# Expert loop of a gated attention and expert kernel: the first register loads of TensorE moved ahead of the first turns, and three result planes fetched one group at a time

## The chip, the core and the metric

The kernel runs on one core of a Trainium2 chip. The engines of a core work side by side and wait for each other through semaphores: TensorE (PE, matrix products), VectorE (DVE), ScalarE (ACT), GpSimd (POOL) and SyncE (SP, which here issues nearly all plain DMAs). The metric is the device time of one launch in microseconds; lower is better. Times given as positions (1820.73) count from the start of the profiled execution.

## What is computed

Four gated layers act in turn on x, which has 16 sequences of 128 tokens with 256 features. The change touches only the last one, a layer with 16 experts of which each token uses four. Cut to what matters:

```python
x2 = rmsnorm(hid, ln2_w).reshape(-1, h)                 # 2048 tokens x 256
top_w, top_i = jax.lax.top_k(softmax(x2 @ gate_w.T), 4) # four experts a token
wfull = sum over the four of one_hot(top_i, 16) * top_w / sum(top_w)
gu = jnp.einsum('th,eih->tei', x2, w1)                  # gate and value, 2 x 176 an expert
act = silu(gu[..., :176]) * gu[..., 176:]
down = jnp.einsum('tei,ehi->teh', act, w2)
routed = jnp.einsum('te,teh->th', wfull, down)
shared = silu(sg) * su @ sh_down_w.T
x = x + jnp.tanh(g_ffn[1]) * (hid + (routed + shared))
```

## The kernel before

The last layer sorts the (token, expert) pairs by expert and pads each expert's run to tiles of 128 rows, 79 tiles in all. POOL gathers a tile's rows from DRAM (tensor `token_rows`) with an indirect DMA, and scatters the tile's results back to DRAM (tensor `slot_results`) with another. A token's four results go to four **planes** of 2048 rows there, plane by plane in the order of its experts.

**The start of the loop.** While the last units of the shared expert run, PE does `turn_ahead`: it turns (transposes) the rows of tiles 0 to 2 with two products each (line 3256). Then comes `last_down`, the twelve products of the last shared unit, and then the loop of `tensor`. The loop's first step `gates_and_values(0)` waits until the weights of all 16 experts have been split into a high and a low part, then loads 32 registers with two instructions (line 3275): where in SBUF the weights of the experts of tiles 0 to 15 start. Then its products run. The same two loads come again for tiles 16, 32, 48 and 64.

ACT, after `turn_ahead` has given it the first turned tile, rounds that tile (`round_x(0)`, line 3219) and only then splits the last six experts (`last_highs`, line 2540); the last of these also waits until `last_down` is done. DVE subtracts to get the low parts (`last_lows`, line 2545), and that is what PE waits for.

**The tile loop.** In each turn PE does the gate and value products of tile i, the down products of tile i-4, turns the hidden tile i-2 and turns the rows of tile i+3. ACT applies Silu, copies results and rounds; DVE multiplies and subtracts. POOL alternates scatters and gathers in program order.

**The planes.** SP runs ahead of the end of the loop. `until` holds, for the last four experts, how many scatters must have landed before all rows of a plane are there: plane 3 first, then 2, 1 and 0. For each plane SP waits for the four scatter semaphores `sent`, then issues four loads of 512 KB, one for each **group** of four sequences (`load_plane`, line 3161), from `slot_results` into SBUF, with a semaphore `planes_in` for each of the 16 loads.

**The end.** After its last tile DVE adds the planes of groups 0, 1 and most of 2 to x, group by group and in each group from plane 3 to plane 0 (line 3380), each add waiting for its own load. PE and ACT sum the rest (group 3 and the last sequence of group 2) in PSUM. SP then stores four groups of the output (line 3174) in order.

Of the kernel before, what the change touches and what calls it, by code (L numbers as in the profile page):

```python
# [54 lines left out]
def after(eng, sem, value):  # L55

    if not (isinstance(value, int) and value <= 0):
        eng.wait_ge(sem, value)
# [1529 lines left out]
EXPERTS, EXPERT_HID, SHARED_HID, TOPK = 16, 176, 352, 4  # L1588
QHD = 192
HALF_HID = EXPERT_HID // 2  # L1590
W_COLS = KT * 2 * EXPERT_HID
D_COLS = 2 * DIM
# [871 lines left out]
PLANES = 4  # L2464
# [636 lines left out]
def routed_experts(nc, stack, x_sb, ident, first, big, sort, before, slots, results, out):  # L3101
# [32 lines left out]
    planes_in = [s.sem(f"planes_in{n}_{k}") for n in range(GROUPS) for k in range(PLANES)]  # L3134
# [4 lines left out]
    NT = SLOT_TILES  # L3139
    BATCH_LOAD = 16  # L3140
# [3 lines left out]
    at_gu, at_d = {}, {}  # L3144

    def hT_of(t):
        return turn_ps[(t + 2) % 3][0:HALF_HID, 0:2, :]
# [7 lines left out]
    def all_sent(eng):  # L3155
        for k in range(Y_BUFS):
            eng.wait_ge(sent[k], 16 * len(range(k, NT, Y_BUFS)))

    def load_plane(eng, n, k):
        a = PLANE * k + GT * n  # L3160
        eng.dma_start(pl[PLANES * n + k], results[a:a + GT, :].rearrange("(p b) c -> p b c", b=GB))\
           .then_inc(planes_in[PLANES * n + k], 16)


    def sync(sp):
        def store(n):
            b = slice(GB * n, GB * n + GB)
            if n < GROUPS - 1:
                sp.wait_ge(added, PLANES * (n + 1))
            if n == GROUPS - 2:  # L3170
                sp.wait_ge(summed, 1)
            if n == GROUPS - 1:
                sp.wait_ge(summed, len(SUMS))
            sp.dma_start(out[b].rearrange("b p n -> p b n"), x_sb[:, b, :]).then_inc(stored, 16)

        sp.wait_ge(sort.acc_psum, sort.units)
        for g_ in range(GROUPS):
            after(sp, x_kept, g_)
            sp.dma_start(x0[:, :, :], before[GB * g_:GB * g_ + GB].rearrange("b p n -> p b n")).then_inc(ld_x0, 16)
        sp.wait_ge(x_kept, GROUPS)  # L3180
        sp.wait_ge(sort.table_own, sort.tables_made)
        until = [sp.value_load(first.until[0:1, j, k:k + 1], min_val=16 * GB, max_val=16 * (NT // Y_BUFS + 1))
                 for j in range(PLANES) for k in range(Y_BUFS)]
        for j in range(PLANES):
            for k in range(Y_BUFS):
                sp.wait_ge(sent[k], until[Y_BUFS * j + k])
            for n in range(GROUPS):
                load_plane(sp, n, PLANES - 1 - j)
        for n in range(GROUPS):
            store(n)  # L3190
        all_sent(sp)
        sp.wait_ge(stored, 16 * GROUPS)
# [59 lines left out]
    def turn_x(pe, t):  # L3252
        first.fetched(pe, t)
        after(pe, x_lo, t - 2)
        for k in range(KT):
            mm = pe.transpose(xT_of(t)[:, k, :], xg(t)[:, P * k:P * k + P], ident[:, :])  # L3256
        mm.then_inc(xT_psum, 1)

    def turn_ahead(pe):
        pe.wait_ge(sort.ids_ready, 1)  # L3260
        pe.wait_ge(sort.silu_ready, sort.units - 1)
        for t in range(AHEAD):
            turn_x(pe, t)

    def tensor(pe):
        def gates_and_values(t):
            if t == 0:
                pe.wait_ge(sort.table_own, sort.tables_made)
                pe.wait_ge(sort.hid_lo, sort.units)
                pe.wait_ge(first.w_lo, LOWERED)  # L3270
                pe.wait_ge(first.w_last, EXPERTS - LOWERED)
            if t % BATCH_LOAD == 0:
                n = min(BATCH_LOAD, NT - t)
                for row, table, top in ((0, at_gu, 2 * W_COLS), (1, at_d, D_COLS)):
                    _, got = nc.values_load_multi_w_load_instructions(
                        first.etab[0:1, row, t:t + n], engines=(mybir.EngineType.PE,), min_val=0,
                        max_val=top * (EXPERTS - 1),
                        skip_runtime_bounds_check_because="a count of at most fifteen ends times the block width")
                    for k in range(n):
                        table[t + k] = got[k]  # L3280
            pe.wait_ge(x_lo, t + 1)
            after(pe, hid_ready, t - 2)
            v, p, n = at_gu[t], t % 3, 2 * EXPERT_HID
            for kt in range(KT):
                h = big[:, ds(v + n * kt, n)]
                l = big[:, ds(v + (W_COLS + n * kt), n)]
                pe.matmul(gu_ps[p][:, 0:n], xh[:, p, kt, :], h, start=(kt == 0), stop=False)  # L3287
                pe.matmul(gu_ps[p][:, 0:n], xh[:, p, kt, :], l, start=False, stop=False)  # L3288
                mm = pe.matmul(gu_ps[p][:, 0:n], xl[:, p, kt, :], h, start=False, stop=(kt == KT - 1))  # L3289
            mm.then_inc(gu_psum, 1)  # L3290

        def turn_h(t):
            pe.wait_ge(hid_ready, t + 1)
            after(pe, hT_ready, t - 2)
            pe.wait_ge(x_lo, min(t + 3, NT))
            for k in range(2):
                mm = pe.transpose(hT_of(t)[:, k, :], hid[:, t % 3, HALF_HID * k:HALF_HID * k + HALF_HID],
                                  ident[:, :])
            mm.then_inc(hT_psum, 1)

        def down(t):
            pe.wait_ge(hT_ready, t + 1)
            after(pe, y_copied, t - 1)
            if t == 0:
                pe.wait_ge(first.ld_d, 16)
                pe.wait_ge(sort.x_added, GROUPS)
            for k in range(2):
                mm = pe.matmul(y_ps[t % 2][:, 0:DIM], hT[:, t % 3, k, :], first.down[:, ds(at_d[t] + DIM * k, DIM)],  # L3308
                               start=(k == 0), stop=(k == 1))
            mm.then_inc(y_psum, 1)  # L3310

        for i in range(NT + 4):
            if 0 <= i < NT:
                gates_and_values(i)
            if 0 <= i - 4 < NT:
                down(i - 4)
            if 0 <= i - 2 < NT:
                turn_h(i - 2)
            if i + 3 < NT:
                turn_x(pe, i + 3)  # L3320
        pe.wait_ge(hid_ready, NT)
        pe.wait_ge(x_lo, NT)
        pe.wait_ge(x_kept, GROUPS)
        for b, w, bank in SUMS:
            pe.matmul(bank[:, 0:DIM * w], ident[:, :], x_sb[:, b:b + w, :], start=True, stop=False)
        for j in range(PLANES):
            k = PLANES - 1 - j
            pe.wait_ge(planes_in[PLANES * (GROUPS - 2) + k], 16)
            pe.wait_ge(planes_in[PLANES * (GROUPS - 1) + k], 16)
            for b, w, bank in SUMS:  # L3330
                part = pl[PLANES * (b // GB) + k][:, b % GB:b % GB + w, :]
                mm = pe.matmul(bank[:, 0:DIM * w], ident[:, :], part, start=False, stop=(j == PLANES - 1))
                if j == PLANES - 1:
                    mm.then_inc(sum_psum, 1)
# [47 lines left out]

    loop = ExpertLoop()
    loop.sync, loop.gpsimd, loop.tensor, loop.scalar, loop.vector = sync, gpsimd, tensor, scalar, vector
    loop.turn_ahead, loop.round_x, loop.pick_weight, loop.rest_x, loop.ahead = turn_ahead, round_x, pick_weight, rest_x, AHEAD
    return loop


def expert_layer(nc, res, early, expert_w, expert_d, consts, slots, results, filled, gate, before, out):

    x_sb, ident = res["x"], res["ident"]
    with ExitStack() as middle:
        m = Scope(nc, middle, "w")
        m.sb("all", [P, EXPERTS * 2 * W_COLS], F32R)
        first = ExpertWeights(nc, middle, expert_w, expert_d)
        sort = sort_and_share(nc, middle, x_sb, ident, first, early, consts, gate, slots, filled)
        loop = routed_experts(nc, middle, x_sb, ident, first, early.big, sort, before, slots, results, out)
        with nc.Block() as block:

# [178 lines left out]
```

## Time and profile before

| | us |
|---|---|
| median of 3 runs | 1878.21 |
| range of these runs | 1876.43 to 1879.74 |
| the profiled execution's own time | 1884.78 |
| span of the profiled execution, first to last instruction | 1883.0 |

The profiled execution took 6.6 us longer than the median run. Its span is what the positions below are measured in; another 1.8 us lie around the span. The last layer takes about the last 350 us, its tile loop about 225 of them.

### The profile page before, as it was taken

The page shows a single profiled execution, that of the slowest core. Times are in us where ns is not written, and L with a number is a line of the kernel's source. Part 1 is how long each engine was busy: PE and PEld are TensorE (multiplying, and loading weights), DVE is VectorE, ACT ScalarE, POOL GpSimd, SP SyncE. Part 2 cuts the span into 40 slices and gives each one's busy share as a digit, 9 for nine tenths or more (in the row PEclk, how much of TensorE's full clock was granted, in tenths as well). Part 3 has the DMA queues.
Part 4 walks back from the last instruction along what each step waited for, and adds up shares of the span by engine and source line. Part 5 has one row for each costly group of instructions (what it writes and reads, how often), then busy time and mean ns, then how long its engine had stood idle before and what let it go on. Part 6 is the DMA issues. An engine that isn't in the chain of part 4 may idle for free. (4 is left out here: it accounts for less than half of the span.)

```text
span 1883.0 us, 34343 instructions
## 1 busy us (share of the span) xinstructions
PE 1723.8 (92%) x11722; PEld 1448.1 (77%) x11722; DVE 1150.6 (61%) x2605; ACT 979.7 (52%) x2535; POOL 518.1 (28%) x570
## 2 busy tenths in 40 slices
PE   7999996897699999999999999999999987698886
PEld 6666663655588888888888888888888886588774
DVE  6689883897655656556566655555555658533334
ACT  2588874586254454445555545454454437344442
POOL 4133321253411111111122111111111212656663
PEclk7799995898899999999999999999999988899999
DMA  4111121202100100100100021001000033423346
GB/s 150 58 36 36 36 81 37 112 2 93 49 13 1 46 12 12 35 12 12 35 23 23 12 60 35 12 13 35 1 12 1 1 79 117 135 78 110 99 137 216
DMA packets 48915, 97.39 MB, mean 52 GB/s; under 512 B 7466, under 2 KB 29146, under 8 KB 47764
## 3 DMA queue, kind: packets, MB, share of 16 engines
q1 hardware_dynamic: 40023, 72.44, 12.7%
q0 software_dynamic: 7584, 21.37, 3.9%
q8 instruction: 103, 1.69, 0.4%
q10 hardware_dynamic: 1144, 1.40, 0.2%
q14 instruction: 61, 0.50, 0.1%
HBM read 73.85 MB, written 20.97 MB: 50 GB/s over the span
## 5 line engine op out<-in xcount | busy, mean ns | idle before, releaser
L2050 POOL TENSOR_TENSOR hold_wq<-hold_wq,ca_rsum 128x512 f32<-128x512 f32 x128 | 133.3, 1042 | 815.1 <-DVE ca_rsum L2290 815.1
L1906 ACT ACTIVATE hold_wq<-hold_wq,ca_nb,c_rqs 128x128 f32<-128x128 f32 x256 | 123.3, 483 | 227.2 <-DVE ca_nb L2285 227.2
L1906 ACT ACTIVATE hold_wq<-hold_wq,ca_nb,ca_evens 128x128 f32<-128x128 f32 x256 | 123.3, 483 | 226.7 <-DVE ca_nb L2285 226.7
L712 DVE TENSOR_REDUCE a_mx<-a_s 128x2 f32<-128x512 f32 x256 | 164.8, 681 | 43.5 <-PE a_s L584 40.7
L503 ACT ACTIVATE a_prob<-a_s 128x512 f32<-128x512 f32 x256 | 146.9, 601 | 62.1 <-PE a_s L604 61.0
L2066 PE MATMUL ca_qk<-early_x,ca_wqkv_h 128*128 128x512 f32 x384 | 161.5, 421 | 11.3 <-DVE ca_wqkv_l L2235 11.3
L2068 PE MATMUL ca_qk<-early_x,ca_wqkv_l 128*128 128x512 f32 x384 | 152.3, 397 | 0.0
L2067 PE MATMUL ca_qk<-early_x,ca_wqkv_h 128*128 128x512 f32 x384 | 151.7, 395 | 0.0
L2187 PE MATMUL ca_acc<-ca_wo_h,ca_oT_h 128*128 128x256 f32 x512 | 145.1, 283 | 0.1
L2189 PE MATMUL ca_acc<-ca_wo_h,ca_oT_l 128*128 128x256 f32 x512 | 144.4, 282 | 0.0
L2188 PE MATMUL ca_acc<-ca_wo_l,ca_oT_h 128*128 128x256 f32 x512 | 144.4, 282 | 0.0
L2109 PE MATMUL ca_s<-ca_qk 128*128 128x128 f32 x1024 | 135.7, 275 | 7.6 <-issue 7.6
L2128 PE MATMUL ca_oT<-hold_wq,ca_values 128*128 128x128 f32 x1024 | 135.4, 275 | 0.1
L2109 PEld LDWEIGHTS ca_s<-ca_qk 128*128 128x128 f32 x1024 | 125.7, 192 | 9.4 <-issue 9.2
L2290 DVE RECIPROCAL ca_rsum<-ca_sums 128x4 f32<-128x4 f32 x128 | 22.8, 178 | 168.0 <-ACT hold_wq L1906 168.0
L2128 PEld LDWEIGHTS ca_oT<-hold_wq,ca_values 128*128 128x128 f32 x1024 | 124.4, 192 | 0.2 <-issue 0.2
L2280 DVE TENSOR_TENSOR hold_wq<-ca_s,hold_wk 128x512 f32<-128x512 f32 x128 | 88.0, 688 | 54.5 <-PE ca_s L2109 53.8
L604 PE MATMUL a_s<-a_qs,a_ks 32*128 32x256 f32 x512 | 100.3, 355 | 10.0 <-ACT a_prob L503 8.7
L2297 DVE SCALAR_TENSOR_TENSOR ca_oT_l<-ca_oT,ca_bv,ca_oT_h 128x512 fp32r<-128x512 f32 x64 | 48.1, 751 | 92.6 <-ACT ca_oT_h L1920 92.6
L3308 PE MATMUL e_acc<-mw_down,t_hTs 88*128 x316 | 85.9, 395 | 19.2 <-ACT t_hTs L3236 11.4
L2187 PEld LDWEIGHTS ca_acc<-ca_wo_h,ca_oT_h 128*128 128x128 f32 x512 | 97.3, 190 | 5.7 <-DVE ca_oT_l L2299 0.4
L2188 PEld LDWEIGHTS ca_acc<-ca_wo_l,ca_oT_h 128*128 128x128 f32 x512 | 97.1, 190 | 4.9
(491 smaller groups left out, 4890.5 us busy)
## 6 DMA issues: line engine op xcount, KB each, us to landing
early_big<-slot_results SPq DMA_DIRECT2D x16, 512.0 KB, 6.8
mw_raw<-in_d_expert_w SPq DMA_DIRECT2D x12, 352.0 KB, 4.3
a_heads<-a_osb SPq DMA_DIRECT2D x124, 32.0 KB
a_wraw<-a_heads SPq DMA_DIRECT2D x31, 128.0 KB, 2.1
mw_down<-in_d_expert_d SPq DMA_DIRECT2D x1, 2816.0 KB
token_rows<-early_rows SPq DMA_DIRECT2D x1, 2176.0 KB
hold_wk<-in_c_wkT SPq DMA_DIRECT2D x1, 2064.0 KB
hold_wq<-in_c_wqT SPq DMA_DIRECT2D x1, 2064.0 KB
```

The costliest lines, as they stand in the source:

```text
L503: act.activation(prob[:, w % PR, :, :], s2_bank(w)[:, :, :], ACT.Exp, scale=1.0 / A_ROOT)\
L712: dve.tensor_reduce(mx[:, b % 2, :, h], s1_bank(b, u)[:, :, :], AX.X, ALU.max)\
L1906: ins = act.activation(prob[:, p, b, :], prob[:, p, b, :], ACT.Exp, bias=nb[:, p, b:b + 1], scale=row_scale[layer][:, r:r + 1], accum_out= ...
L2050: pool.tensor_tensor(prob[:, k % 2, :, :], prob[:, k % 2, :, :], rsum[:, k % 2, :].unsqueeze(2).broadcast_to([P, GB, TOKENS]), ALU.mult)\
L2066: pe.matmul(out, ah, bh, start=start, stop=False)
L2067: pe.matmul(out, ah, bl, start=False, stop=False)
L2068: return pe.matmul(out, al, bh, start=False, stop=stop)
L2109: mm = pe.matmul(s_ps[:, b, :], qk[:, p, 0, tok], qk[:, p, 1, tok], start=True, stop=True)
L2128: mm = pe.matmul(oT_ps[:, b, :], v[:, g_ % 2, b, c], pT[:, p, b, :], start=True, stop=True)
L2187: pe.matmul(acc[:, b, :], ah, bh, start=(h == 0 and b % 2 == 0), stop=False, skip_group_check=True)
L2188: pe.matmul(acc[:, b, :], ah, bl, start=False, stop=False, skip_group_check=True)
L2189: mm = pe.matmul(acc[:, b, :], al, bh, start=False, stop=(h == 3), skip_group_check=True)
```

## The change

Two edits. On PE, the wait for the tables and the first pair of register loads move from `gates_and_values(0)` to the start of `turn_ahead`; the later four pairs stay where they were. On SP, for planes 3, 2 and 1 each group's load is followed by a wait until that load has landed; the four loads of plane 0 are issued together as before.

```diff
@@ sync
             for k in range(Y_BUFS):
                 sp.wait_ge(sent[k], until[Y_BUFS * j + k])
             for n in range(GROUPS):
-                load_plane(sp, n, PLANES - 1 - j)
+                k = PLANES - 1 - j
+                load_plane(sp, n, k)
+                if j < PLANES - 1:
+                    sp.wait_ge(planes_in[PLANES * n + k], 16)
@@ tensor
+    def load_ends(t):
+        n = min(BATCH_LOAD, NT - t)
+        for row, table, top in ((0, at_gu, 2 * W_COLS), (1, at_d, D_COLS)):
+            _, got = nc.values_load_multi_w_load_instructions(
+                first.etab[0:1, row, t:t + n], engines=(mybir.EngineType.PE,), min_val=0,
+                max_val=top * (EXPERTS - 1),
...
+            for k in range(n):
+                table[t + k] = got[k]
+
     def turn_ahead(pe):
+        pe.wait_ge(sort.table_own, sort.tables_made)
+        load_ends(0)
         pe.wait_ge(sort.ids_ready, 1)
         pe.wait_ge(sort.silu_ready, sort.units - 1)
         for t in range(AHEAD):
@@ gates_and_values
             if t == 0:
-                pe.wait_ge(sort.table_own, sort.tables_made)
                 pe.wait_ge(sort.hid_lo, sort.units)
                 pe.wait_ge(first.w_lo, LOWERED)
                 pe.wait_ge(first.w_last, EXPERTS - LOWERED)
-            if t % BATCH_LOAD == 0:
-                n = min(BATCH_LOAD, NT - t)
...
+            if t and t % BATCH_LOAD == 0:
+                load_ends(t)
```

On PE, at the end of the shared expert, the order of instructions differs as follows: `TENSOR_LOAD mw_etab` are the register loads, `e_l`, `e_c` and `e_g` the PSUM banks of the first three turned tiles, and the products into `e_acc` behind them are `last_down`.

```order
 L2713 MATMUL e_acc<-early_d_l,hid_h 128x256
 L2714 MATMUL e_acc<-early_d_h,hid_l 128x256
-L3256 MATMUL e_l<-ident,mw_rows 128x128 x2
-L3256 MATMUL e_c<-ident,mw_rows 128x128 x2
-L3256 MATMUL e_g<-ident,mw_rows 128x128 x2
+L3265 TENSOR_LOAD mw_etab x2
+L3259 MATMUL e_l<-ident,mw_rows 128x128 x2
+L3259 MATMUL e_c<-ident,mw_rows 128x128 x2
+L3259 MATMUL e_g<-ident,mw_rows 128x128 x2
 L2711 MATMUL e_acc<-early_d_h,hid_h 128x256
 L2713 MATMUL e_acc<-early_d_l,hid_h 128x256
```

The two loads now stand ahead of the three turns and of `last_down`; the turns are the same, three lines further down in the file.

On SP, this is the end of the queue before: the loads of planes 1 and 0 and the output stores. The four names `t_sent2,t_sent3,b_bb_r,a_vT_blank` are the four `sent` semaphores (two of them are shown under the name that an earlier stage gave the same semaphore).

```order
L3161 DMA early_big_69<-slot_results 128x1024 [waits t_sent2,t_sent3,b_bb_r,a_vT_blank]
L3161 DMA early_big_69<-slot_results 128x1024 x3
L3161 DMA early_big_69<-slot_results 128x1024 [waits t_sent2,t_sent3,b_bb_r,a_vT_blank]
L3161 DMA early_big_69<-slot_results 128x1024 x3
L3174 DMA out_x<-x_sb 128x4x256 [waits t_added] x2
L3174 DMA out_x<-x_sb 128x4x256 [waits t_summed,t_added]
L3174 DMA out_x<-x_sb 128x4x256 [waits t_summed]
```

And this is the same end of SP's queue with the change; `t_planes_in1_1` is the semaphore of group 1, plane 1.

```order
L3161 DMA early_big_69<-slot_results 128x1024 [waits t_sent2,b_bb_r,t_sent3,a_vT_blank,t_planes_in3_2]
L3161 DMA early_big_69<-slot_results 128x1024 [waits t_planes_in0_1]
L3161 DMA early_big_69<-slot_results 128x1024 [waits t_planes_in1_1]
L3161 DMA early_big_69<-slot_results 128x1024 [waits t_planes_in2_1]
L3161 DMA early_big_69<-slot_results 128x1024 [waits t_sent2,b_bb_r,t_sent3,a_vT_blank,t_planes_in3_1]
L3161 DMA early_big_69<-slot_results 128x1024 x3
L3174 DMA out_x<-x_sb 128x4x256 [waits t_added] x2
```

Each load of plane 1 now waits for the load ahead of it, and the first load of plane 0 waits for the last load of plane 1 besides the scatters.

## Rows read from the trace of the kernel before

**Rows 1.** The page's first line.
```profile
span 1883.0 us, 34343 instructions
```
**Rows 2.** Stages: stretch, length, busy us PE PEld DVE ACT POOL, clock, DMA share, GB/s.
```profile
1800.00:1820.00 20.00, 14.08 (x72) 12.33 (x71) 5.18 (x25) 6.63 (x22) 11.35 (x12) 0.83 0.26 82
1820.00:1840.00 20.00, 16.59 (x101) 14.74 (x99) 5.91 (x27) 8.91 (x29) 12.14 (x13) 1.00 0.86 267
```
**Rows 3.** The chain that ended last, at the loop's start: start us, us, what.
```profile
1621.36 0.40 ACT t_xh L3219
...
1630.65 0.90 DVE early_big L2545
1631.56 2.77 issue
1634.33 0.65 PE e_u L3287
```
**Rows 4.** PE's register loads (line 3275): count, nanoseconds min/median/max.
```profile
L3275 PEldq TENSOR_LOAD <-mw_etab x10: 1104/1166/1770, 1631.7 to 1811.6; - x10
```
**Rows 5.** PE's timeline, first product behind later register loads; idle time in brackets.
```profile
1722.13 0.42 PE L3287 MATMUL e_u<-early_big,t_xh 128*128 x1 [1.04 <-issue]
...
1765.95 0.42 PE L3287 MATMUL e_u<-early_big,t_xh 128*128 x1 [0.97 <-issue]
...
1813.62 0.66 PE L3287 MATMUL e_g<-early_big,t_xh 128*128 x1 [2.58 <-issue]
```
**Rows 6.** Timelines of DVE, PE, ACT: last table, first turn, last split.
```profile
1616.51 0.16 DVE L2940 TENSOR_SCALAR mw_until<-e_due 1x16 int32<-1x16 f32 x1
...
1620.01 0.38 PE L3256 MATMUL e_l<-ident,mw_rows 128*128 128x128 f32 x2
...
1629.83 0.79 ACT L2540 ACTIVATE early_big<-mw_raw 128x704 fp32r<-128x704 f32 x1 [4.69 <-DMA a_wraw<-a_heads]
```
**Rows 7.** SP's timeline: first loads of planes 3 to 0, last output store.
```profile
1820.73 1.29 SPq L3161 DMA_DIRECT2D early_big<-slot_results  x3
...
1832.47 2.59 SPq L3161 DMA_DIRECT2D early_big<-slot_results  x4
...
1843.02 1.68 SPq L3161 DMA_DIRECT2D early_big<-slot_results  x3
...
1854.85 2.00 SPq L3161 DMA_DIRECT2D early_big<-slot_results  x3
...
1877.23 0.37 SPq L3174 DMA_DIRECT2D out_x<-x_sb  x1
```
**Rows 8.** Two lone 512 KB loads: issue, packets to 1710.2 and 1766.3.
```profile
1706.79 0.38 SPq L3179 DMA_DIRECT2D mw_raw<-x_before  x1
...
q1 hardware_dynamic: 528, 0.52, 45.3%
...
1762.95 0.36 SPq L3179 DMA_DIRECT2D mw_raw<-x_before  x1
...
q1 hardware_dynamic: 528, 0.52, 51.9%
```
**Rows 9.** Issue to landing: 352 KB loads of 1570 to 1590, then plane loads.
```profile
DMA to landing us min/median/max: 2.9/3.0/3.5
...
DMA to landing us min/median/max: 6.8/6.8/6.8
```
**Rows 10.** DMA queues from 1825 to 1831.1: packets, MB, share of 16 engines.
```profile
q1 hardware_dynamic: 438, 1.57, 65.4%
q0 software_dynamic: 242, 0.70, 34.0%
```
**Rows 11.** Waits after 1800: total us, times, longest.
```profile
PE e_l L3256 <- DMA mw_raw<-token_rows,mw_ids: 8.2, 3, 4.4
```
**Rows 12.** DVE's plane adds: the timeline's merged row, then durations by form.
```profile
1860.13 14.78 DVE L3380 TENSOR_TENSOR x_sb<-x_sb,early_big 128x1024 f32<-128x1024 f32 x12
...
L3380 DVE TENSOR_TENSOR x_sb<-x_sb,early_big x12: 958/1225/1227, 1860.1 to 1874.0; 128x1024 f32<-128x1024 f32 x8, 128x768 f32<-128x768 f32 x4
```

More of the change, by code:

```diff
@@ L3257, in turn_x @@
         mm.then_inc(xT_psum, 1)
+    def load_ends(t):
[4 more added lines that the diff above has]
+                max_val=top * (EXPERTS - 1),
+                skip_runtime_bounds_check_because="a count of at most fifteen ends times the block width")
+            for k in range(n):
+                table[t + k] = got[k]
     def turn_ahead(pe):
+        pe.wait_ge(sort.table_own, sort.tables_made)
+        load_ends(0)
         pe.wait_ge(sort.ids_ready, 1)
@@ L3271, in gates_and_values @@
                 pe.wait_ge(first.w_last, EXPERTS - LOWERED)
-            if t % BATCH_LOAD == 0:
-                n = min(BATCH_LOAD, NT - t)
[L3274 to L3280, printed above, removed]
+            if t and t % BATCH_LOAD == 0:
+                load_ends(t)
             pe.wait_ge(x_lo, t + 1)
```

## The prediction

> **What bounds the kernel now.** I read the page first, for the span [rows 1], then the stages of the last layer [rows 2], the chain of waits at the loop's start [rows 3], and SP's timeline with the DMA traffic at its end [rows 7 to 10]. Everything ahead of 1600 us is untouched, so the question is about two places.
>
> The first is the start of the tile loop. PE's last products of the shared expert begin just after 1620, and its first gate product begins only at 1634.33. What it waits for is DVE: the last low part of an expert's weights ends at 1631.56 [rows 3]. The remaining 2.77 us are marked "issue": nobody is waited for, and PE's own sequencer is at work. Two register loads stand there, at 1.1 to 1.8 us each [rows 4].
>
> The second is the end. The four loads of a plane are issued within some 2 us, at 1820.73, 1832.47, 1843.02 and 1854.85 [rows 7]. While a batch is under way the 16 DMA engines are nearly full: from 1825 to 1831.1 the plane loads (q1) take 65% and POOL's gathers and scatters (q0) 34% of them [rows 10]. The DMA share of the whole stretch from 1820 to 1840 is 0.86, against 0.26 in the 20 us ahead of it [rows 2]. After 1800 PE waits 8.2 us in three places for late gathers [rows 11]. The output then hangs on DVE's twelve adds from 1860.13, 14.78 us without a gap [rows 12], on PE's sums beside them, and on the last store, issued at 1877.23 [rows 7].
>
> **Edit 1, the register loads.** It takes the 2.77 us of "issue" out of the path behind the weights [rows 3] and leaves the handing over of a semaphore, 0.1 us as between DVE's adds (below): 2.67 us off. The loads themselves don't vanish. They now stand ahead of the first turn, and behind that turn stand ACT's rounding, then its six weight splits, then DVE's low parts, which PE waits for: in the rows, the turn at 1620.01, the rounding at 1621.36, the last split at 1629.83 [rows 3, 6]. `last_down`, which the last split waits for, is behind the loads too. So what delays the turn delays the release at 1631.56 by as much.
>
> How much is that? PE's sequencer works ahead of the array, so a load begins while products issued earlier still run. The trace has the same pair of loads in mid-loop: it opened a gap of 1.04 and 0.97 us, and of 2.58 us in one case with longer loads [rows 4, 5]. At the new place twelve products of the unit ahead are queued, as in the loop, and the tables are ready since 1616.67 [rows 6], so the nearest rows are the first two: about 1.0 us late. The bounds are nothing (all covered, gain 2.67) and the whole pair (gain near nothing). I take 2.67 - 1.04 = **1.6 us gained**. The loop behind it runs from PE to ACT to DVE to POOL without a fixed date, so I let the whole shift through: plane 3 can be asked for at 1820.73 - 1.6 = 1819.1.
>
> **Edit 2, the planes.** Nothing is added but waits. What is queued behind each is SP's next load, and behind the twelfth the four loads of plane 0, and behind these the output stores. What it gives: fewer plane packets in front of a gather, so part of the 8.2 us [rows 11] comes back to PE. What it costs: twelve loads in series instead of three batches of four.
>
> The price of one load in series, c, has no row. The nearest are loads of the same size that nothing follows, under the same POOL traffic: the two loads of `x_before`. Issued at 1706.79 and 1762.95, they had moved all of their 0.52 MB by 1710.2 and 1766.3 [rows 8], 3.4 us after the issue; the semaphore comes some tenths later and the next issue follows at once. That makes 3.6 us. Their POOL traffic was a little lighter than that of the last tiles, so I take c = 3.7. The lower bound is the 2.9 to 3.0 us of 352 KB without POOL traffic [rows 9]. Upper bounds are 6.8 us, the landing that the trace tells of a plane load with others about it [rows 9], and about 4.5 us if only POOL traffic slows it: from 1825 the batch moved 1.57 MB in 6.1 us, 2.0 us for each 0.52 MB, on top of some 2 us of start and landing [rows 10].
>
> By rows 8 one load costs 3.6 to 3.7 us. The Trainium skill, "DMA: Bandwidth & Descriptors", section "Anatomy of one DMA", puts a DMA at about 2.0 us fixed plus bytes over 436 GB/s: 3.2 us for this one, and about 6.8 us for four that overlap. The 6.8 us of rows 9 agrees with it for the batch; rows 8 lie above it for a lone load among gathers. With 3.2 in place of 3.7 the sum below would come out 6.5 us lower. The same rule speaks against the edit: a load that is waited for pays its fixed part alone.
>
> Now the sum. Twelve loads at 3.7 us are 44.4 us, so plane 0 is asked for at 1819.1 + 44.4 = 1863.5. Before, it was asked for at 1854.85 [rows 7], so SP is 8.7 us late there: the planes come every 10 to 12 us in the rows, and four loads in series need 14.8. From there to the end:
> - group 0 of plane 0 lands: 3.7
> - DVE adds it, then four adds for group 1 and four for group 2: 5 x 1.225 + 4 x 0.958 = 10.0, and 0.1 between adds (14.78 us against 13.6 busy [rows 12]): 10.8
> - DVE's end to the third store: 0.4; to the fourth: 0.4 (an issue takes 0.37 [rows 7])
> - the last issue to the span's end, as before: 1883.0 - 1877.23 = 5.8
>
> That is 21.1 us, so the span ends at 1863.5 + 21.1 = 1884.6, or **1.6 us later than 1883.0**. Each 0.1 us of c moves it by 1.3 us, since the landing of group 0 counts as a thirteenth load. PE's sums need the last group of plane 0, some 4 us after group 0, and then about 3 us: they are done before DVE. What edit 2 gives to the gathers ends in a wait: DVE reaches its adds some us earlier and stands before group 0 of plane 0.
>
> The profiled execution stands 6.6 us above the median run. I know no reason why the two edits should differ by that, so I add the 1.6 us to the median: 1878.2 + 1.6 = **1879.8 us**. Within 0.2% (3.8 us) a measurement of this kernel can hardly tell a change.
>
> **The rivals.**
> - *Series loads stay slow* (chance 0.38, slower). If gathers and scatters hold each load up to 4.0 us, the sum gives +5.4; at 4.5 us +12, 1890. For it: the batches' own pace under POOL traffic [rows 10]. Against it: rows 8 had POOL traffic too. It decides from c = 3.9 up.
> - *The gathers win* (chance 0.12, faster). With c at 3.2 us or below and the register loads wholly covered, plane 0 is asked for at 1818.1 + 38.4 = 1856.5; the span ends at 1877.1, 6 us off: 1872.3. Then DVE's adds hardly wait, and the 2.67 us of edit 1 and some of the 8.2 us of late gathers show. For it: 2.9 to 3.0 us for 352 KB [rows 9]. Against it: both lone loads among POOL traffic took more [rows 8]. This is also where the skill's figure leads.
> - *Edit 1 doesn't do what it says* (part of the likeliest case): the delay of the turn eats it all, 1.6 us more, 1881.4; the gap of 2.58 us [rows 5] speaks for it; against it, that gap belongs to the longest loads, up to 1.77 us [rows 4].
>
> **How the numbers follow.** The likeliest case, c between 3.3 and 3.9 us, gives -3.6 to +4.2 us and holds 0.50: 1874.6 to 1882.4 for it alone. Slower beyond 0.2% has 0.38, faster beyond it 0.12. The range for 8 in 10 reaches from 1874.5, which leaves out most of the fast case, to 1889.5, which takes c to about 4.45; beyond it lies c towards 6.8.
>
> **What would show it.** In the changed profile: PE's first gate product 0.1 us behind the last low part, not 2.8, and that low part itself about 1 us later than 1631.56. On SP sixteen plane loads of which twelve stand 3.5 to 4 us apart without a break, and plane 0 asked for near 1863. On DVE three adds, a wait for plane 0 of group 0, then nine adds in a row. PE's waits for late gathers well below 8.2 us. The prediction is wrong if SP is idle between planes (loads faster than the tiles make them), if DVE doesn't wait there, or if the twelve loads are much more than 3.9 us apart.

## The result, and the profile after

The changed kernel takes 1887.78 us in the median of 13 runs (1885.01 to 1891.65), against 1880.18 us for the kernel before in runs beside it (1874.70 to 1886.52). The ratio is **1.0045, with an interval of 1.0033 to 1.0056**: about 8 us slower. That is inside the range, but it is not the case that I held likeliest (no change that can be told, +1.6 us). It is the rival *Series loads stay slow*.

The first line of the page after stands against 1883.0 us in [rows 1]:

```profile
span 1889.9 us, 34343 instructions
```

SP's timeline after answers to [rows 7]. The windows show the first load of planes 3, 2 and 1 (their second to fourth loads are left out), the four loads of plane 0 and the last two stores:

```profile
1818.66 0.34 SPq L3161 DMA_DIRECT2D early_big<-slot_results  x1
...
1836.64 0.32 SPq L3161 DMA_DIRECT2D early_big<-slot_results  x1
...
1853.96 0.32 SPq L3161 DMA_DIRECT2D early_big<-slot_results  x1
...
1868.29 1.97 SPq L3161 DMA_DIRECT2D early_big<-slot_results  x4
...
1882.59 0.93 SPq L3174 DMA_DIRECT2D out_x<-x_sb  x2
```

Plane 3 is asked for 2.07 us earlier than before, plane 0 is asked for 13.4 us later. Twelve loads in series took 1868.29 - 1818.66 = 49.6 us, 4.14 us each, counted from one issue to the next. They are not alike: the first eight take 35.3 us, 4.41 each; the last four, after DVE is through with the tiles, 14.3 us, 3.58 each. The DMA queues of these two stretches (packets, MB, share of 16 engines), first 1818.7 to 1854, then 1854 to 1868.3:

```profile
q1 hardware_dynamic: 1152, 4.19, 36.9%
q0 software_dynamic: 973, 2.74, 29.5%
...
q1 hardware_dynamic: 576, 2.10, 44.2%
q0 software_dynamic: 275, 0.73, 13.4%
```

q0 is POOL's gathers and scatters: 29.5% of the engines beside the slow loads, 13.4% beside the faster ones. DVE's timeline shows where the time goes; it answers to [rows 12]:

```profile
1853.48 2.55 DVE L3387 TENSOR_TENSOR x_sb<-x_sb,early_big 128x1024 f32<-128x1024 f32 x2
1857.66 1.23 DVE L3387 TENSOR_TENSOR x_sb<-x_sb,early_big 128x1024 f32<-128x1024 f32 x1 [1.63 <-DMA early_big<-slot_results]
1871.77 10.79 DVE L3387 TENSOR_TENSOR x_sb<-x_sb,early_big 128x1024 f32<-128x1024 f32 x9 [12.88 <-DMA early_big<-slot_results]
```

DVE reaches its adds 6.65 us earlier than in [rows 12], stands 12.88 us before group 0 of plane 0 and then has nine adds left. The waits after 1800 (total us, times, longest) say the same, with the gathers' side of it against the 8.2 us of [rows 11]:

```profile
DVE x_sb L3387 <- DMA early_big<-slot_results: 14.5, 2, 12.9
...
PE e_l L3259 <- DMA mw_raw<-token_rows,mw_ids: 3.9, 2, 2.3
```

At the loop's start, PE's, ACT's and again PE's timeline: the first turn, the rounding that waits for it, the first gate product. They answer to [rows 3, 6]:

```profile
1619.44 0.41 PE L3259 MATMUL e_l<-ident,mw_rows 128*128 128x128 f32 x2 [1.02 <-issue]
...
1628.24 0.38 ACT L3222 ACTIVATE t_xh<-e_l 128x256 fp32r<-128x256 f32 x1 [6.48 <-remote]
...
1634.58 0.65 PE L3294 MATMUL e_u<-early_big,t_xh 128*128 x1 [9.11 <-DVE early_big L2545]
```

The 2.77 us of "issue" behind the weights are gone: the first gate product now follows DVE's last low part, 0.34 us behind it. The loads opened a gap of 1.02 us ahead of the turn, as taken. But ACT's rounding begins 8.8 us behind the turn, where it was 1.35 us before, and the first gate product stands at 1634.58 instead of 1634.33.

### The profile page after: what moved, and what is told of

Same layout as the page of the kernel before. It is cut to its first block and busy times, and to the rows that moved or that the text cites. A ratio compares the mean times of both kernels' runs of the same rounds, so it can differ in the third digit from the quotient of the medians.

```text
span 1889.9 us, 34343 instructions
## 1 busy us (share of the span) xinstructions
PE 1731.9 (92%) x11722; PEld 1453.3 (77%) x11722; DVE 1150.2 (61%) x2605; ACT 979.1 (52%) x2535; POOL 517.3 (27%) x570
```

## The experiments

**Each edit by itself.** First the register loads ahead of the turns, with the planes in batches:

```diff
     def turn_ahead(pe):
+        pe.wait_ge(sort.table_own, sort.tables_made)
+        load_ends(0)
```

> The kernel before with edit 1 alone: the first pair of register loads ahead of the first turns, planes in batches of four. Theory A (the whole loss is the price of loads in series): no loss here; ratio 0.999 to 1.0005, that is between 2 us gained and 1 us lost, and plane 3 asked for 0 to 2 us earlier than in the kernel before. Theory B (the delay of the turn comes through to the weights and to the whole loop, and is part of the loss): 2 to 4 us slower, ratio 1.001 to 1.002. What the prediction's step says: 1.6 us gained, ratio 0.9991.

Measured: 0.9997, interval 0.9981 to 1.0012. Then the planes alone:

```diff
                 load_plane(sp, n, k)
+                if j < PLANES - 1:
+                    sp.wait_ge(planes_in[PLANES * n + k], 16)
```

> The kernel before with edit 2 alone: planes 3, 2 and 1 one group at a time, register loads where they were. Theory A: the whole loss stands here, +8 to +10 us, ratio 1.0043 to 1.0053, with twelve loads of about 4.1 us each and plane 0 asked for some 13 to 15 us later than in the kernel before. Theory B: only a part of it, +4 to +6 us, ratio 1.002 to 1.003, loads of 3.7 us.

Measured: 1.0059, interval 1.0038 to 1.0080 (6 runs, where the others have 12), loads of 4.10 us in the mean, plane 0 asked for 49.2 us behind plane 3. The ratio is a little above what theory A said, and the interval holds it. The whole loss stands in the second edit; theory B falls. DVE waits there as in the changed kernel:

```profile
1868.62 10.79 DVE L3383 TENSOR_TENSOR x_sb<-x_sb,early_big 128x1024 f32<-128x1024 f32 x9 [12.59 <-DMA early_big<-slot_results]
```

**How much may be in series.** Planes 3 and 2 alone one group at a time, as a diff against the edit just shown:

```diff
-                if j < PLANES - 1:
+                if j < 2:
```

> The kernel before with planes 3 and 2 one group at a time, planes 1 and 0 in batches of four. Theory A (there is a slack of some 36 us from plane 3 to plane 0, and only what goes beyond it costs): eight loads at 4.4 us are 35 us, plane 1 asked for near 1855 after plane 3 at about 1820, plane 0 some 2 us behind it; group 0 of plane 0 lands 1 to 4 us late; +0 to +4 us, ratio 1.000 to 1.002. Rival (each load in series costs its share of the loss wherever it stands, eight twelfths of it): +5 to +6 us, ratio 1.0027 to 1.0033.

Measured: 1.0007, interval 0.9993 to 1.0021: theory A. Eight loads took 35.2 us, 4.40 each; plane 1 was asked for 35.2 us behind plane 3 and plane 0 2 us after that. DVE stood 6.2 us before plane 0:

```profile
1865.33 10.79 DVE L3383 TENSOR_TENSOR x_sb<-x_sb,early_big 128x1024 f32<-128x1024 f32 x9 [6.21 <-DMA early_big<-slot_results]
```

So the loss isn't shared out over the loads: it is what goes beyond the slack that the tile loop leaves. The table below has the account.

**What a wait costs, and what the bytes cost.** Two loads under way at any time:

```diff
+                m = GROUPS * j + n
+                if 2 <= m < GROUPS * (PLANES - 1):
+                    sp.wait_ge(planes_in[...load m - 2...], 16)
                 load_plane(sp, n, PLANES - 1 - j)
```

> The kernel before with at most two plane loads under way in planes 3, 2 and 1: each of these loads waits until the last but one has landed; plane 0 in one batch without a further wait. Theory A (a load in series pays its fixed part alone): two loads overlap their fixed parts, a load comes every 2.6 to 3.0 us, a plane in 10.4 to 12 us, which is the pace at which the tiles make planes; ratio 0.998 to 1.002 (-4 to +4 us). Rival (POOL's gathers and scatters hold every load, whatever stands beside it): a load every 3.5 us or more, plane 0 asked for 6 us or more later than before; ratio 1.003 and up.

Measured: 0.9996, interval 0.9982 to 1.0010. Plane 0 was asked for 31.2 us behind plane 3, and DVE did not wait for it: theory A, and the rival is out. And two loads, then a wait for both:

```diff
                 load_plane(sp, n, k)
+                if j < PLANES - 1 and n % 2:
+                    sp.wait_ge(planes_in[PLANES * (n - 1) + k], 16)
+                    sp.wait_ge(planes_in[PLANES * n + k], 16)
```

> The kernel before with planes 3, 2 and 1 loaded two groups at a time: two loads issued together, then a wait until both have landed. It splits the 4.1 us of one load in series into a part that is paid once a wait and a part for the bytes. Theory A (start and landing are paid once a wait, some 2 us, and each load's own traffic is some 2 us): a pair takes 5.5 to 6.3 us, six pairs 33 to 38 us, plane 0 asked for at the time of the kernel before or up to 3 us later; ratio 0.999 to 1.0015. Rival (the traffic of POOL holds every load for its 4.1 us): a pair takes 7.5 to 8.3 us, and the loss is that of twelve loads in series, ratio 1.003 to 1.005.

Measured: 0.9998, interval 0.9983 to 1.0012; six pairs in 38.0 us, 6.34 each, from 1809.51 to 1847.52:

```profile
1809.51 0.82 SPq L3161 DMA_DIRECT2D early_big<-slot_results  x2
...
1847.52 1.96 SPq L3161 DMA_DIRECT2D early_big<-slot_results  x4
```

So a pair costs far less than twice a load, and the rival (7.5 to 8.3 us a pair) is out; 6.34 lies at the upper end of theory A. How the price splits depends on the load that the pair is held against. Against 4.12 us, the mean of the two runs in series, the second load of a pair adds 6.34 - 4.12 = 2.2 us, and 1.9 us are paid once a wait. But the pairs ran almost wholly beside the tiles, and the loads that did so took 4.4 us: then the second load adds 1.9 us, and 2.5 us are paid once a wait. The Trainium skill, "DMA: Bandwidth & Descriptors", section "Anatomy of one DMA", gives about 2.0 us fixed for a transfer that GpSimd issues; these loads are issued by SyncE, and their 1.9 to 2.5 us lie near it. Its 436 GB/s would give an estimate of 1.2 us for the bytes, where these runs have 1.9 to 2.2, with POOL's transfers beside.

Put together, in us of each profile (the first add is where DVE leaves the tile loop):

| | plane 3 to plane 0 asked for | plane 3 to DVE's first add | DVE's wait for plane 0 | ratio |
|---|---|---|---|---|
| before | 34.1 | 39.4 | 0 | |
| loads early, batches | 31.6 | 38.9 | 0 | 0.9997 |
| by twos | 31.2 | 36.0 | 0 | 0.9996 |
| pairs in series | 38.0 | 35.6 | 2.3 | 0.9998 |
| two planes serial | 37.2 | 34.9 | 6.2 | 1.0007 |
| three planes serial | 49.2 | 34.4 | 12.6 | 1.0059 |
| the changed kernel | 49.6 | 34.8 | 12.9 | 1.0045 |

The second column is what the edit gives: with one plane load under way at a time the tiles end 3 to 5 us sooner. (Three more profiles with batches, those of the next runs on the register loads, have 37.7 to 39.1 there.) The third column is what takes it back:

```profile
1850.33 14.77 DVE L3383 TENSOR_TENSOR x_sb<-x_sb,early_big 128x1024 f32<-128x1024 f32 x12
...
1851.29 10.79 DVE L3384 TENSOR_TENSOR x_sb<-x_sb,early_big 128x1024 f32<-128x1024 f32 x9 [2.28 <-DMA early_big<-slot_results]
```

These are DVE's adds by twos, which wait for nothing, and the last nine of pairs in series. For the last three rows, wait less gain against the kernel before is 1.7, 7.6 and 8.3 us; the ratios are worth 1.3, 11.1 (interval 7.1 to 15.0) and 8.5 us. Two loads at a time and pairs should by this account gain 1.5 to 3.4 us, and their times show no gain that can be told; the two rows are one profile each.

**Doubt about the tail.** DVE has nine adds behind plane 0 only because it goes group by group. The changed kernel with the adds plane by plane:

```diff
-        for n in range(GROUPS - 1):
+        for j in range(PLANES):
...
-            for j in range(PLANES):
+            for n in range(GROUPS - 1):
```

> The changed kernel with DVE's twelve adds in the order of the planes (plane 3 of groups 0 to 2, then 2, 1, 0) in place of group by group, and the stores' waits to match. In the changed kernel DVE stands 12.9 us before group 0 of plane 0 and then has nine adds, 10.8 us. By DVE alone three adds would be left behind plane 0, and 7 us would go: ratio to the kernel before 1.000 to 1.0015. Theory A (plane 0 itself sets the end, for PE's and ACT's sums too, which in the changed kernel end only 0.8 us ahead of DVE): 0.5 to 1.5 us less than the changed kernel, ratio 1.0035 to 1.005.

Measured: 1.0025, interval 1.0009 to 1.0041. The ratio lies between the two expectations, and its interval touches that of the changed kernel. The profile shows why less than 7 us went: DVE ends its adds at 1877.7, and the last store waits for ACT's last sum, which needs PE's:

```profile
1878.03 1.19 PE L3339 MATMUL e_l<-early_big,ident 128*128 128x256 f32 x2 [3.08 <-DMA early_big<-slot_results]
...
1882.67 0.60 ACT L3252 ACTIVATE x_sb<-e_g 128x512 f32<-128x512 f32 x1 [1.11 <-PE e_g L3339]
```

So plane 0 holds DVE's and PE's shares alike, and an order that suits DVE alone leaves PE's share at the end.

**Why the first edit gives nothing.** The loads where they were, but ahead of the weights' wait:

```diff
             if t % BATCH_LOAD == 0:
...
+            if t == 0:
+                pe.wait_ge(sort.hid_lo, sort.units)
+                pe.wait_ge(first.w_lo, LOWERED)
+                pe.wait_ge(first.w_last, EXPERTS - LOWERED)
             pe.wait_ge(x_lo, t + 1)
```

> The kernel before with the first pair of register loads where they were, behind last_down, but ahead of the three waits for the weights and the hidden rows in place of behind them. The turns and last_down are not delayed. If the 2.77 us of issue behind the weights are path: 2.0 to 2.7 us gained, ratio 0.9986 to 0.9989, first gate product 0.1 to 0.7 us behind the last low part. Rival: the loop makes up for a start that is 2.7 us later by the wait that follows some products on, or its end is set by scatters and planes; then within 0.5 us, ratio 0.9997 to 1.0003.

Measured: 0.9994, interval 0.9977 to 1.0012; it holds both expectations, so the size is too small to tell. So it was made larger: five pairs of loads, late and early.

```diff
-                for row, table, top in ((0, at_gu, 2 * W_COLS), (1, at_d, D_COLS)):
+                for r, (row, table, top) in enumerate(((0, at_gu, 2 * W_COLS), (1, at_d, D_COLS)) * (1 if t else 5)):
...
+                        if t or k % 5 == r // 2:
```

> The kernel before with five pairs of the first register loads in place of one, where the one stood, behind the weights' wait; each pair gives a fifth of the registers, so all ten loads stand. Eight loads more at the median 1.17 us are 9.4 us. Theory A (the start of the loop is on the path to the end, as the prediction took it): the whole 9 to 11 us come through, ratio 1.0048 to 1.006, and so a single pair there is worth its 2.7 us. Rival (the loop makes up a late start, its end is set by scatters or planes): under 3 us, ratio below 1.0016.

> The kernel with edit 1 alone, but with five pairs of register loads ahead of the first turns in place of one; planes in batches of four. Theory A (what stands ahead of the turn delays the turn, ACT's rounding, the splits and the weights one for one, apart from about 1.5 us of queued products): 8 to 10 us slower than the kernel before, ratio 1.0043 to 1.0053. Rival (the turn's semaphore comes several us behind the turn in most executions anyway, so a later turn is hidden by that): 2 to 5 us, ratio 1.001 to 1.0027.

Measured: late 1.0026 (1.0010 to 1.0041), early 1.0012 (0.9998 to 1.0025). Late, the ten loads kept PE for 12.1 us behind the weights, 9.3 more than in [rows 3], and about 4.9 us came through: between the two expectations. Early, the turn stood behind a gap of 10.35 us, and some 2.3 us came through, as the rival had it. Late:

```profile
1637.73 0.65 PE L3288 MATMUL e_u<-early_big,t_xh 128*128 x1 [18.66 <-issue]
```

Early, turn and rounding:

```profile
1625.87 0.66 PE L3256 MATMUL e_l<-ident,mw_rows 128*128 128x128 f32 x2 [10.35 <-issue]
...
1626.62 0.38 ACT L3219 ACTIVATE t_xh<-e_l 128x256 fp32r<-128x256 f32 x1 [11.40 <-PE e_l L3256]
```

Between these two runs all five pairs move from late to early, and that is worth 4.9 - 2.3 = 2.6 us, so one pair is worth some 0.5 us (an estimate; the intervals are as wide as the difference).

What may cover the loads showed in the times of PE's semaphores. POOL issues ten gathers back to back at the loop's start, one each 1.25 us. In ten of the eleven profiles that have this train it is still under way when the first tiles' products are issued. There the semaphores of one to three tiles come in time, and the next ones come in a burst, 0.2 to 1.3 us behind the train's last packets: last packet at 1642.65 and burst from 1643.95 in the kernel before (the expectation below has 1643.4 for the packet, which was too late), 1646.92 and 1647.36 in the changed one, 1641.64 and 1641.94 in the one with the loads early. So a shorter train was tried:

```diff
-X_AHEAD, X_BUFS = 26, 40
+X_AHEAD, X_BUFS = 20, 40
```

> The kernel before with 20 in place of 26 tiles gathered ahead of the loop: of the ten gathers that POOL issues back to back at the loop's start four stay, six go to the loop among the scatters. In the profiles so far PE's semaphores of the first tiles come in one burst, within 0.6 us of the end of that train of gathers (1643.4 and 1643.95 in the kernel before, 1646.9 and 1647.36 in the changed one), whether the first gate product stood 2.77 us earlier or not. Theory T (the train holds PE's first tiles, so that it and not the register loads sets the loop's start): the train ends 7.5 us earlier, 3 to 7 us faster, ratio 0.996 to 0.9984. Rival (the train is beside the point, or the six gathers cost the loop as much): ratio 0.999 and up.

> The kernel before with three edits: 20 tiles gathered ahead in place of 26, register loads ahead of the weights' wait but behind last_down, and at most two plane loads under way. If the parts add: the short train's 3 to 7 us, 1 to 2 us for the register loads (half of what they take, as five pairs of loads showed), and 2 us for gathers that wait less behind plane loads; ratio 0.994 to 0.9965. Rival (they all shorten the same wait, or the end is set elsewhere): the ratio of the short train alone.

Measured: the short train 1.0014 (0.9996 to 1.0031), the three together 1.0000 (0.9979 to 1.0020). No gain: theory T falls as far as the time goes, and the three edits do not add up. But the wait that theory T named did go. Stages of the kernel before from 1634 on (length, busy us of PE, PEld, DVE, ACT, POOL with instructions, clock, DMA share, GB/s):

```profile
1634.00:1650.00 16.00, 11.50 (x51) 10.54 (x52) 3.79 (x19) 3.60 (x12) 5.68 (x6) 0.71 0.24 62
1650.00:1700.00 50.00, 46.31 (x265) 41.22 (x265) 15.83 (x72) 21.91 (x74) 30.46 (x31) 0.96 0.28 85
1700.00:1750.00 50.00, 43.62 (x263) 38.84 (x261) 17.94 (x74) 21.09 (x72) 32.58 (x34) 1.00 0.35 108
1750.00:1800.00 50.00, 43.36 (x256) 38.45 (x257) 18.45 (x78) 23.07 (x78) 31.27 (x31) 1.00 0.31 95
```

And with the short train:

```profile
1634.00:1650.00 16.00, 15.89 (x89) 14.98 (x90) 6.72 (x30) 7.61 (x23) 3.95 (x4) 0.87 0.08 27
1650.00:1700.00 50.00, 44.27 (x250) 39.64 (x249) 14.65 (x68) 20.41 (x70) 31.25 (x32) 0.93 0.29 88
1700.00:1750.00 50.00, 43.45 (x248) 37.99 (x247) 18.23 (x77) 20.78 (x71) 33.52 (x34) 0.97 0.35 110
1750.00:1800.00 50.00, 42.78 (x245) 37.69 (x243) 16.12 (x66) 19.43 (x65) 30.98 (x32) 0.97 0.31 96
```

Over the first 16 us PE does 89 products instead of 51 and ACT 23 instructions instead of 12. Over the next three stages PE does 41 fewer and ACT 18 fewer, while POOL does about the same number of transfers, 98 against 96. That fits a head start of PE that is given back to a loop going at POOL's pace. But no run here took POOL's work away, so it was not shown that POOL sets the pace; the six gathers that moved into the loop may also have cost it as much as the short train gave.

## Why the prediction was wrong in its likeliest case, by its steps

- **The price of one load in series**, taken as 3.7 us, is the step that failed. It measured 4.14 us (4.10 in the run by itself; single loads in the two took 3.3 to 5.3). It was taken from two lone loads [rows 8], with 0.1 us added since "their POOL traffic was a little lighter". It was much lighter: in the 3.6 us of those loads q0 had 18.8% and 13.1% of the engines, near the last four loads of the changed kernel (13.4%, 3.58 us). Among the last tiles q0 had 29.5%, and there a load took 4.41. The prediction did have the other row, [rows 10], and from it the bound of 4.5 for loads that POOL's traffic slows; it chose the rows that were lone over the row that had the place's traffic. And it left a third lone load out, which stands between the two in the trace before. All of its 0.52 MB had moved 3.7 us after its issue (from 1732.87 to 1736.56):

```profile
1732.87 0.36 SPq L3179 DMA_DIRECT2D mw_raw<-x_before  x1
...
q1 hardware_dynamic: 528, 0.52, 51.9%
q0 software_dynamic: 95, 0.29, 24.8%
```

With the same tenths for the semaphore that is 3.9 us or a little more, where by the prediction's own words its slow rival begins.

- **What slows a load** is read from rows, not shown by a change: no run took POOL's transfers from beside the loads. Of the 44 loads in series in four profiles (the changed kernel, three planes, two planes, adds by plane) the nine with q0 under 15% took 3.3 to 3.7 us and the twelve with 35% or more 4.6 to 5.2; the 23 between lie anywhere from 3.4 to 5.6, so the share alone does not fix the price.
- **The 6.8 us of rows 9** were read as the landing of a batch. They belong to one load, the third of plane 0 (issued at 1855.69). From first issue to last packet the four batches before took 8.8 to 11.1 us, so the 6.8 us agree with no batch.
- **The sum** was right in form. Plane 3 at 1818.66 (forecast 1819.1), twelve loads 49.6 us (44.4), from plane 0 to the end 21.6 us (21.1): 1889.9 instead of 1884.6. Of these 5.3 us the price of the loads is 5.2. That plane 3 came within 0.5 us of the forecast is luck, as the last two points say.
- **What the gathers gain** went as the prediction said, which gave it no size: it ends in a wait for plane 0. It is 4.6 us in this pair of profiles. PE's waits in the row of late gathers fell from 8.2 to 3.9 us.
- **PE's sums before DVE's adds** was right, but only just: ACT's last sum begins at 1881.19, DVE's last add ends at 1882.6. The sums behind plane 0, taken as about 3 us, took 4.6 (1876.55 to 1881.15): their last products ran at 1.91 us a pair instead of 1.02 (the last section has the clock).
- **Edit 1**, taken as 1.6 us, is nothing that can be told (-0.6 us, interval -3.6 to +2.3); the estimate from the runs with five pairs is 0.5. The 1.02 us of delay ahead of the turn was right. The step that failed is "I let the whole shift through": of the 9.3 us of late loads that were added some 4.9 came through. Why stays open. With one pair of loads, early or late, the tiles behind the first one to three are held until the train of POOL's gathers ends; but with the shorter train that wait went, and no time was gained. The rival *Edit 1 doesn't do what it says* was right about the size, but not for its reason.
- **The prediction's times stood against one profile.** The loop's first gate product lies between 1624.6 and 1634.5 us in the profiles of five kernels whose code is the same up to there (before, by twos, pairs, two planes and three planes serial): the turns themselves lie 6 us apart, and their semaphore comes up to 9 us behind them. The 2.07 us by which plane 3 came earlier in the changed profile can't be told from that.

No version here beats the kernel before by more than its measurement can tell.

## What to carry to other kernels

Loads put in series cost nothing here until their sum passed the slack that the consumer leaves, and from there what went beyond it: compare count times price with that slack, and take the price from rows with the same traffic beside it, since here it was 3.6 us beside 13% and 4.4 us beside 29%. Use every such row that the trace has: the one left out here was the one that spoke for the slow case. Two loads under way took the wait away here, without a gain in time that can be told. A gap marked "issue" need not be worth its length, here 2.77 us that came to nothing measurable, and adding the same cost several times over shows how much of it comes through.

## What was not expected of the hardware

PE's semaphores come late while POOL issues indirect gathers back to back. In the changed kernel the first turn's products begin at 1619.44 and end by 1620.3, but the three turns' semaphores come at 1628.15 to 1628.24, 0.8 us behind the last packet of the first train (1627.31). With the first train over, the same semaphore came at its product's end (1626.54 against 1626.52, five pairs early). The Trainium skill, "Perfetto Trace Analysis", section "Summary: the profiler window per engine type", says that a matmul's end in a profile is an estimate and that the semaphore's way is not in it. Here the semaphores came up to 9.1 us behind that end; the page gives no size, and nothing here says which of the two it is. Whether PE's array stood still or only its semaphores were late, no run here shows. In the kernel before the first turn's semaphore came 0.9 us behind its product though the train went on, so the train by itself isn't the whole condition; that stays open.

The second: the granted clock of PE's sums. In the kernel before, the sums follow the tiles without a pause, the granted clock is 1.00 from the first to the end of the last, and two products of 512 columns take 1.02 us. In the changed kernel the sums behind the last load of plane 1 and behind plane 0 stand after pauses of PE of 4.19 and 3.54 us; the mean granted clock from 1868 to the end is 0.58, and the same two products take 1.91 us. Of the two levels, 1.2 and 2.4 GHz, these belong to the lower. Before, then after:

```profile
1865.66:1876.60 10.94, 10.91 (x31) 5.51 (x29) 8.52 (x8) 1.36 (x3) 2.57 (x3) 1.00 0.42 142
...
1868.00:1889.90 21.90, 9.21 (x12) 3.69 (x12) 9.96 (x9) 1.58 (x3) 0.00 (x0) 0.58 0.55 192
...
1876.55 1.19 PE L3339 MATMUL e_l<-early_big,ident 128*128 128x256 f32 x2 [3.54 <-DMA early_big<-slot_results]
...
1879.24 1.91 PE L3339 MATMUL e_g<-early_big,ident 128*128 128x512 f32 x2
```
